# A graph-attention kernel: VectorE's order of work in a step rewritten, one normalisation moved to ScalarE, GpSimd's passes gated

## The diff under test

- VectorE makes all eight `g_lo`; GpSimd makes none.
- The banks are taken in another order (`turn`).
- LN2's normalisation of vb into xo is four passes of ScalarE with scale and bias; VectorE makes the shift nm2 for it.
- The second exponential of each attention, and that of the ELU, is written over its source in PSUM; the first network gets a tile e0 of its own.
- GpSimd's passes over xo (g2, beta2, and the residual in the last layer) stand at the end of the same step, behind waits for the row dots, the first network's dots and x1.
- VectorE's jobs, and with them ScalarE's and GpSimd's, are put in another order; the statistics of the first network's output go one step later. Waits are adapted.

```diff
-        turn = [0, 1, 2, 3, 0, 2, 1, 3]
+        turn = [0, 2, 3, 1, 2, 0, 3, 1]
...
                     if late(s - 1) is not None:
-                        pe.wait_ge(elu_parts, st.nth0(late(s - 1)))
+                        pe.wait_ge(elu_sum, st.nth0(late(s - 1)))
...
-                    act.activation(e1[:, t, :], src, ACT.Exp, bias=cols[:, 0, t:t + 1])
-                    a = act.activation(e2[:, t, :], src, ACT.Exp, bias=cols[:, 1, t:t + 1], scale=SLOPE)
+                    act.activation(e[:, t, :], src, ACT.Exp, bias=cols[:, 0, t:t + 1])
+                    a = act.activation(src, src, ACT.Exp, bias=cols[:, 1, t:t + 1], scale=SLOPE)
...
-                        if c not in POOL_LOW:
-                            act.wait_ge(g_hi_ready, st.nth(s, C, c + 1))
-                            full = block_in
-                        else:
-                            full = g_full
-                            if c == POOL_LOW[0] and early(s - 1) is not None:
-                                act.wait_ge(masks0_ready, st.nth0(early(s - 1)))
-                                act.wait_ge(masks_sum, st.nth0(early(s - 1)))
-                            elif c == POOL_LOW[1]:
-                                act.wait_ge(g_lo_pool, st.nth(s, 2, 1))
-                        act.activation(full, block_in, ACT.Gelu, bias=bias).then_inc(gelu_done, 1)
+                        act.wait_ge(g_hi_ready, st.nth(s, C, c + 1))
+                        act.activation(block_in, block_in, ACT.Gelu, bias=bias).then_inc(gelu_done, 1)
...
+                    exps(e1, ps_s, cc).then_inc(e12_ready, 1)
+                if v1 is not None:
+                    act.wait_ge(cc0_ready, st.nth0(v1))
+                    if v1:
+                        act.wait_ge(et0_ps, st.nth0(v1 - 1))
+                    exps(e0, ps_s0, cc0).then_inc(e12_0_ready, 1)
                 if v0 is not None:
                     act.wait_ge(nm4_ready, st.nth0(v0))
                     if v0 >= 2:
                         act.wait_ge(agg0_done, st.nth0(v0 - 2, T))
                     if v0 >= CH + 2:
                         act.wait_ge(h_out, 16 * st.nth0(v0 - 2))
-                    norm_relu(h0[v0 % 2], xin[0], rs4, nm4).then_inc(h0_ready, 1)
-                if v1 is not None:
-                    act.wait_ge(cc0_ready, st.nth0(v1))
-                    if live(s + 2):
-                        act.wait_ge(et_ps, st.nth(s + 2))
-                    exps(ps_s0, cc0).then_inc(e12_0_ready, 1)
+                    normed(h0[v0 % 2], xin[0], rs4, nm4, ACT.Relu).then_inc(h0_ready, 1)
+                if live(s - 1):
+                    act.wait_ge(nm2_ready, st.nth(s - 1))
+                    if live(s - 2):
+                        act.wait_ge(y_out, 16 * st.nth(s - 2))
+                    else:
+                        act.wait_ge(h_out, 16 * XO_IDLE)
+                    normed(xo, vb, rs2, nm2, ACT.Identity).then_inc(z2_ready, 1)
+                if v3 is not None:
+                    act.wait_ge(nm3_ready, st.nth0(v3))
+                    normed(made(v3), elu_r, rs3, nm3, ACT.Relu).then_inc(x_made, 1)
...
+                        act.activation(elu_r[:, t, :], src, ACT.Relu, scale=rinv0[:, t:t + 1])
+                        a = act.activation(src, src, ACT.Exp, scale=rinv0[:, t:t + 1])
+                        if t % 2 == 1:
+                            a.then_inc(elu_parts, 1)
...
-                    ins = dve.scalar_tensor_tensor(out=e1[:, t, :], in0=e1[:, t, :], scalar=1.0, in1=e2[:, t, :],
-                                                   op0=ALU.mult, op1=ALU.max, accum_out=rs[:, t:t + 1])
+                    ins = dve.scalar_tensor_tensor(out=e[:, t, :], in0=e[:, t, :], scalar=1.0,
+                                                   in1=scores[:, t * P:(t + 1) * P], op0=ALU.mult, op1=ALU.max,
+                                                   accum_out=rs[:, t:t + 1])
...
-                g_low(3)
+                g_low(2)
                 if live(s + 1):
                     dve.wait_ge(rs1_ready, st.nth(s + 1))
-                    normalise(ub, ub, mv1, rs1, z_ready)
+                    for t in range(T):
+                        ins = dve.tensor_scalar(ub[:, t, :], ub[:, t, :], mv1[:, t, 0:1], rs1[:, t:t + 1],
+                                                ALU.subtract, ALU.mult)
+                    ins.then_inc(z_ready, 1)
+                g_low(3)
+                if v0 is not None:
+                    dve.wait_ge(xin_in, 16 * st.nth0(v0))
+                    statistics(xin[0], st4, st4_ready)
+                    dve.wait_ge(st4_ready, st.nth0(v0))
                 g_low(4)
-                if not only_middle(s):
-                    second_statistics()
+                g_low(5)
+                if v0 is not None:
+                    if not live(s):
+                        dve.tensor_copy(spare[:, 2:2 + T], neg_half[:, :])
+                    moments(st4, mv4, mv4_ready)
+                    variance(st.nth0, v0, mv4, ve4, mv4_ready, ve4_ready)
+                second_statistics()
                 g_low(6)
-                if not only_middle(s):
-                    second_variance()
+                second_variance()
                 g_low(7)
-                if v3 is not None:
-                    dve.wait_ge(rs3_ready, st.nth0(v3))
-                    dve.scalar_tensor_tensor(out=nm3[:, :], in0=mv3[:, :, 0], scalar=-1.0, in1=rs3[:, :],
-                                             op0=ALU.mult, op1=ALU.mult).then_inc(nm3_ready, 1)
-                if v0 is not None:
-                    input_statistics()
+                mask_sums()
                 if live(s + 1):
                     for k in range(K1):
                         dve.wait_ge(zt_hi_ready, st.nth(s + 1, K1, k + 1))
@@ -957,67 +951,51 @@
                                                 ALU.subtract)
                     ins.then_inc(zt_lo_ready, 1)
                 if v0 is not None:
-                    input_variance()
+                    shift(st.nth0, v0, mv4, rs4, nm4, rs4_ready, nm4_ready)
+                if live(s - 1):
+                    shift(st.nth, s - 1, mv2, rs2, nm2, rs2_ready, nm2_ready)
                 if only_middle(s):
-                    second_statistics()
                     first_biases()
-                    second_variance()
-                else:
-                    second_normalise()
+                next_dots(range(T // 2))
+                if v3 is not None:
+                    dve.wait_ge(x1_ready, st.nth0(v3))
+                    statistics(elu_r, st3, st3_ready)
+                    dve.wait_ge(st3_ready, st.nth0(v3))
+                    dve.tensor_copy(spare[:, 2:2 + T], neg_half[:, :])
+                    moments(st3, mv3, mv3_ready)
+                    variance(st.nth0, v3, mv3, ve3, mv3_ready, ve3_ready)
                 if live(s + 2):
-                    weights(st.nth, s + 2, rsum, rinv, e12_ready, e_ready, rinv_ready)
+                    weights(st.nth, s + 2, e1, ps_s, rsum, rinv, e12_ready, e_ready, rinv_ready)
+                if v3 is not None:
+                    shift(st.nth0, v3, mv3, rs3, nm3, rs3_ready, nm3_ready)
                 if not only_middle(s):
                     first_biases()
-                if live(s + 3):
-
-                    dve.wait_ge(x_in, 16 * st.nth(s + 3))
-                    if live(s + 1):
-                        dve.wait_ge(h_scaled, st.nth(s + 1))
-                        dve.wait_ge(zt_ps, st.nth(s + 1))
-                    l3 = layer(s + 3)
-                    row_dots(st.nth, s + 3, dots[(s + 3) % 2], xb[(s + 3) % 2],
-                             lambda j: aw_row[:, l3, j * D:(j + 1) * D], dots_ready, range(T // 2))
-                if v0 is not None:
-                    input_shift()
-                if live(s + 3):
-                    row_dots(st.nth, s + 3, dots[(s + 3) % 2], xb[(s + 3) % 2],
-                             lambda j: aw_row[:, l3, j * D:(j + 1) * D], dots_ready, range(T // 2, T))
+                next_dots(range(T // 2, T))
                 if v2 is not None:
 
-                    dve.wait_ge(elu_parts, st.nth0(v2))
-                    dve.scalar_tensor_tensor(out=elu_e.rearrange("p t d -> p (t d)"),
-                                             in0=elu_e.rearrange("p t d -> p (t d)"), scalar=1.0,
-                                             in1=elu_r.rearrange("p t d -> p (t d)"),
-                                             op0=ALU.min, op1=ALU.add).then_inc(elu_sum, 1)
+                    for r in range(2):
+                        dve.wait_ge(elu_parts, st.nth0(v2, 2, r + 1))
+                        rows = elu_r[:, 2 * r:2 * r + 2, :].rearrange("p t d -> p (t d)")
+                        ins = dve.scalar_tensor_tensor(out=rows, in0=ps_u[r][:, :], scalar=1.0, in1=rows,
+                                                       op0=ALU.min, op1=ALU.add)
+                    ins.then_inc(elu_sum, 1)
```

(102 more changed lines are left out.)

105 lines of the change are left out of this document (39 added, 66 removed).

## What the kernel has to compute

```
h = relu(layernorm(x));  x = x + elu(softmax(mask(leaky(f1_i + f2_j))) @ h)      # f1, f2: dots of rows of h with two vectors
h = relu(layernorm(x))
for l in range(3):                                    # x here is h
    s  = leaky(x @ a_i [i] + x @ a_j [j] + b[l]);  attn = softmax(mask(s))
    h  = layernorm(x + attn @ x) * g1[l] + beta1[l]
    ff = gelu(h @ W1[l] + b1[l]) @ W2[l] + b2[l]      # 256 -> 1024 -> 256
    x  = layernorm(h + ff) * g2[l] + beta2[l]
out = x_residual + x
```

## The kernel as it stood

| what | before |
|---|---|
| time, median of 3 runs | 3086.2 us (3079.88 to 3086.65) |
| profiled execution: its span | 3084.0 us |
| PE (TensorE) busy | 2773.8 us, 90% |
| DVE (VectorE) busy | 2835.6 us, 92% |
| ACT (ScalarE) busy | 1947.7 us, 63% |
| POOL (GpSimd) busy | 1653.8 us, 54% |
| g_lo on VectorE, 128x512 from a bank | 576 x 685 ns |
| g_lo on GpSimd | 192 x 1312 ns |
| VectorE's bias subtraction cc, 128x4 | 128 x 935 ns mean, 160 ns in its quickest executions |
| VectorE's shift of the input normalisation (L892), 128x4 | 2.32 us in one execution of the early step |
| VectorE, xo of one step (four passes), undisturbed | 1.38 us |
| four passes of ScalarE over 128x256 | 2.08 us |
| chain that ended last | DVE 53%, PE 30%, issue 9%, ACT 5% |
| granted TensorE clock from 150 to 2260 us | 0.97 of full speed |

### One profiled run, no edit

The page is one execution under the profiler, slowest core; times in us unless marked ns, Lnnn a source line. Parts: engine busy times, 40 slices in busy tenths (PEclk is TensorE's granted clock), DMA queues, the critical chain, the costliest instruction groups (busy, mean ns, idle before and its releaser), DMA issues.

```text
span 3084.0 us, 52575 instructions
## 1 busy us (share of the span) xinstructions
PE 2773.8 (90%) x16868; PEld 2449.8 (79%) x16868; DVE 2835.6 (92%) x8596; ACT 1947.7 (63%) x3594; POOL 1653.8 (54%) x998
## 2 busy tenths in 40 slices
PE   4598999999999999999899999999989999989898
PEld 3387888887878888888787888888778888888887
DVE  5999999999999999999999999999999988888996
ACT  4686666666666667666666666666666655555553
POOL 2354555565565565555565455556566545453545
PEclk9799999999999999999999999999999999999999
DMA  6422111222121212112222121212222111111111
GB/s 190 154 83 67 59 62 66 72 64 83 57 86 58 71 57 66 54 59 72 90 72 71 48 67 57 71 59 78 69 71 73 59 37 41 43 35 46 46 59 48
DMA packets 120313, 209.70 MB, mean 68 GB/s; under 512 B 12992, under 2 KB 85728, under 8 KB 120032
## 3 DMA queue, kind: packets, MB, share of 16 engines
q1 hardware_dynamic: 120032, 206.26, 20.8%
HBM read 118.15 MB, written 88.08 MB: 67 GB/s over the span
## 4 chain that ended last, share of the span: by engine, by line
DVE 53%; PE 30%; issue 9%; ACT 5%; DMA 1%; DVEq 0%; POOL 0%; SPq 0%; POOLq 0%; ACTq 0%
PE bank L581 16%; PE bank L566 9%; DVE e L814 9%; DVE g_lo L855 8%; DVE st L832 7%; DVE ub L844 4%; DVE ub L920 4%; DVE ub L827 4%; DVE xo L844 3%; DVE cc L806 3%; DVE mv L837 2%; DVE zt_lo L956 2%; PE ps_u L541 1%; DVE vb L904 1%; DVE nm L892 1%
## 5 line engine op out<-in xcount | busy, mean ns | idle before, releaser
L581 PE MATMUL bank<-w_hi,g_hi 128*128 128x256 f32 x3072 | 901.6, 293 | 6.2 <-DVE g_lo L855 4.7
L581 PE MATMUL bank<-w_hi,g_lo 128*128 128x256 f32 x3072 | 876.3, 285 | 0.0
L581 PE MATMUL bank<-w_lo,g_hi 128*128 128x256 f32 x3072 | 875.9, 285 | 0.0
L1043 POOL TENSOR_TENSOR rs<-ve,neg_half 128x4 f32<-128x4 f32 x256 | 267.0, 1043 | 1124.9 <-DVE ve L840 1120.0
L687 ACT ACTIVATE g_hi<-bank,b_eff 128x512 fp32r<-128x512 f32 x768 | 528.5, 688 | 490.2 <-PE bank L566 469.9
L566 PE MATMUL bank<-zt_hi,w_hi 128*128 128x512 f32 x1536 | 664.8, 433 | 128.3 <-DVE vb L904 88.8
L566 PE MATMUL bank<-zt_hi,w_lo 128*128 128x512 f32 x1536 | 623.2, 406 | 0.0
L566 PE MATMUL bank<-zt_lo,w_hi 128*128 128x512 f32 x1536 | 622.9, 406 | 0.0
L581 PEld LDWEIGHTS bank<-w_hi,g_hi 128*128 128x128 f32 x3072 | 591.8, 193 | 13.6 <-DVE g_lo L855 12.8
L581 PEld LDWEIGHTS bank<-w_lo,g_hi 128*128 128x128 f32 x3072 | 591.9, 193 | 0.7
L581 PEld LDWEIGHTS bank<-w_hi,g_lo 128*128 128x128 f32 x3072 | 590.8, 192 | 0.0
(11 more groups left out here) (96 smaller groups left out, 4925.0 us busy)
## 6 DMA issues: line engine op xcount, KB each, us to landing
xb<-x_scratch SPq DMA_DIRECT2D x96, 512.0 KB, 4.1
x_scratch<-xo SPq DMA_DIRECT2D x69, 512.0 KB, 4.9
xin<-in_x SPq DMA_DIRECT2D x40, 512.0 KB, 4.5
r_scratch<-elu_r SPq DMA_DIRECT2D x32, 512.0 KB, 3.0
xin<-r_scratch SPq DMA_DIRECT2D x32, 512.0 KB, 5.8
out<-xo SPq DMA_DIRECT2D x32, 512.0 KB, 5.1
m<-m_scratch SPq DMA_DIRECT2D x96, 128.0 KB, 2.0
x_scratch<-h SPq DMA_DIRECT2D x24, 512.0 KB, 2.6
```

The costliest lines, as they stand in the source:

```text
L581: mm = pe.matmul(y, g[:, c, r * P:(r + 1) * P], w[:, l, c, :], start=(c == 0 and n == 0), stop=(c == C - 1 and n == 2))
L1043: pool.tensor_tensor(rs[:, :], ve[:, :], neg_half[:, :], ALU.pow).then_inc(rs_ready, 1)
```

## Forecast, written ahead of the run

VectorE's order was taken to set the pace, with TensorE's own work a floor below it. The gain, capped by TensorE's slack of 240 us, less some 50 us of ScalarE waits: 3086 - 190 = about 2895 us, range 2810 to 3000.

## Timing with the edit

Faster: a run takes 5.6% less time than it did.

The changed kernel took 2914.8 us (median of 4 runs, 2914.0 to 2915.5) against 3086.3 us: ratio 0.9444, 95% interval 0.9431 to 0.9458, 171.5 us faster.

The account below looks back on a forecast made before the run.

Parts of the forecast that it names:

- GpSimd's passes inflate VectorE's time, and VectorE sets the pace: Steady stretch: VectorE's order sets TensorE's pace; beside GpSimd's xo pass a row dot takes 2.61 us instead of about 0.42.
- Three quarters of some 450 us of held-up time would go: VectorE's dots (90 us), maxima (198), bias subtraction (99) and input shift (about 69): about 340 us of waiting would go.
- VectorE's work would fall by about 395 us: VectorE over the whole kernel: less waiting and work exchanged, about 395 us less in all, over 4 us per step.
- The 69 us for the shift: Shift of the input normalisation on VectorE: about 69 us of the some 450 us held up by GpSimd.
- TensorE's slack, 240 us: TensorE in the steady stretch: 93 - 85.46 is 7.5 us per three steps, 240 us over the kernel, below VectorE's relief.
- New waits on ScalarE: ScalarE gains 2 us per step and serves its jobs in order; new waits take back some 50 us.
- VectorE's taking over 192 g_lo passes: VectorE's work: 192 g_lo passes add 131 us, 384 xo passes given up save 201, 96 tiny shifts add 15.
- conflicts only move and ScalarE delays the weights (3150 us): Opposite case: conflicts move to other VectorE instructions, ScalarE's added passes delay the turned weights, +65 us; slower given 0.07.

## Afterwards

### Why the prediction was right, and where it missed

The forecast was 2895 us (2810 to 3000) and faster; 2914.8 us were measured.

The main cause of the gain is that GpSimd's long passes over xo (the multiplication by g2 and the addition of beta2) no longer run beside VectorE's instructions with two SBUF operands: put behind the three waits for the dots and x1 ("the gate" below), with nothing else changed in the kernel before, they gave 2879.8 us against 3084.6; and with the second exponential of both attentions also written to PSUM ("gate and PSUM" below), 2800.0 us.

- **GpSimd's passes inflate VectorE's time, and VectorE sets the pace.** Right, and the main cause of the gain: with the gate alone on the kernel before the time was 2879.8 instead of 3084.6 us, and with the gate alone taken out of the changed kernel it was 3043.9 instead of 2914.8. With the passes cut to one column, on the kernel before, it was 2777.7.
- **Three quarters of some 450 us of held-up time would go, and VectorE's work would fall by about 395 us.** Too low: the dots lost 76 us, the maxima 198, the bias subtraction 99, and the shift of the input normalisation fell from 1.663 to 0.156 us an execution, 48 us; that is 421 us, and VectorE's busy time fell by 488. The 69 us for the shift had been worked out from one execution of 2.32 us and was too high. The bias subtraction's share is not the gate's: with gate and PSUM alone it still took 943 ns, and it fell to 162 when GpSimd's g_lo passes, which it had met, were gone. The second exponential in PSUM was worth 80 us of kernel time on top of the gate (2879.8 to 2800.0).
- **TensorE's slack, 240 us, caps the gain.** Mis-sized: gate and PSUM alone gained 285 us. The slack was read from TensorE's busy time in three steps (85.46 of 93 us), and busy time is no constant: it fell by 103 us (2773.8 to 2670.7) in that kernel, as the mean granted clock (as a share of full speed) rose from 0.959 to 0.990.
- **New waits on ScalarE, a little in every step, take back some 50 us.** This is the step that failed, by cause and by size. The rest of the change costs 115 us (2914.8 against 2800.0 with gate and PSUM alone). TensorE's waits on ScalarE for the turned weights are 19.6 us, all in the first 400; after that none is left. Unit 0's first product starts at 172.5 us instead of 134.9 before (133.6 with gate and PSUM), and by unit 4 the changed kernel is 67 us behind the one with gate and PSUM: the pipeline fills more slowly, and from 50 to 150 us VectorE is busy for 58.9 us instead of 93.6. Which of the reordered jobs makes the fill longer was not tried; the chain of work there runs through ScalarE's normalisations, which now stand ahead of its ELU. The other loss is in the steady stretch: with the statistics of the next input put back behind the eighth g_lo (the low half of the gelu) the time was 42 us lower, and TensorE's wait for g_lo ahead of the second product fell from 49.9 to 0.2 us. These two, 67 and 42 us, are 109 of the 115.
- **VectorE's taking over 192 g_lo passes was booked as work, 131 us against 201 us given up.** The sum of work was right (125 and 201 us measured), and it was the wrong currency: by this transfer and that of the normalisation to ScalarE the kernel with gate and PSUM became 145 us slower, while VectorE's busy time fell by 154. A g_lo is what frees a bank and starts the second product, so how late it comes counts, and the sum of VectorE's work does not show that: with the old banks TensorE waited 130 us for the third chunk's g_lo.
- The two errors had opposite signs, the gain too small by 45 us or more and the loss too small by 65, and the total came within 20 us. That it came so close is luck.
- **That conflicts only move and ScalarE delays the weights (3150 us)** did not come: with the passes over xo behind the gate the dots took 432 ns and the maxima, which read PSUM, 283, and the turned weights were waited for in the first 400 us alone. One small conflict stayed: the variance of 128x4 beside the passes over hb, 389 ns in the mean against 170 in its quickest executions.

What is shown is each part's price by itself on one of the two kernels. The parts are not additive. That the longer fill costs what it shows at unit 4 is read from the starts of the units, which stay 67 to 75 us apart to the end once the statistics are put back; no run repaired the fill.

### What to carry to other kernels

Where a second engine's long elementwise passes overlap another's two-operand SBUF work, compare the mean duration of a group with its quickest executions before moving any work: here three waits and one changed output operand were worth 285 us, and the transfers of work added to them cost 145 by themselves, 115 with the new banks and order. Time on a bottleneck engine is not all alike: ask which of its instructions releases the next engine, and keep what can wait (statistics, variances) from standing ahead of those. Look at the fill as a stretch of its own after every reordering of a software pipeline: here it lost 67 us that the steady stretch does not show.

### What the runs showed of the hardware

The size of the hold-up does not depend on the size of the held instruction: a 128x4 subtraction took 0.94 us in the mean instead of 0.16, and a 128x4 shift 2.32 us, until the GpSimd instruction beside it ended. Not every GpSimd instruction does it. Before, GpSimd's power of 128x4 ran from 1533.33 to 1534.37, and VectorE's small instructions with two SBUF operands in it kept 0.16 us; the subtraction that met the g_lo pass right behind took 1.23:

```profile
1533.33 1.04 POOL L1043 TENSOR_TENSOR rs<-ve,neg_half 128x4 f32<-128x4 f32 x1 [10.58 <-DVE ve L840]
1534.34 1.29 POOL L1055 TENSOR_TENSOR g_lo<-adj_i,g_hi 128x512 fp32r<-128x512 f32 x1
...
1534.02 0.16 DVE L801 TENSOR_TENSOR small<-small 128x4 f32<-128x4 f32 x1
1534.22 0.16 DVE L803 SCALAR_TENSOR_TENSOR small<-small 128x4 f32<-128x4 f32 x1
1534.41 1.23 DVE L806 TENSOR_TENSOR cc<-small 128x4 f32<-128x4 f32 x1
```

An instruction with a single tensor operand can be held as well: in the changed kernel the variance, a tensor_scalar of 128x4, took 1.50 us at 1396.67 us, until GpSimd's 128x1024 pass over hb ended; its quickest executions took 170 ns.

TensorE's granted clock gave part of the time back when waits were removed. From 700 to 2200 us it was 0.97 before, 0.98 in the changed kernel, and 1.00 with gate and PSUM alone and with the statistics put back. In the kernel before it was 0.50, the lower of the two levels of 1.2 and 2.4 GHz, from 1528 to 1534 us, right after TensorE had paused 3.07 us for vb. In the fill of the changed kernel, with TensorE busy 12.91 of 50 us (100 to 150), it was 0.57. The Trainium skill, "TensorE: Matmul & The Clock Gate", section "What's actually happening", says that the clock is set by how busy the engine has been; these stretches agree.
